# Products of zeros on TensorE ahead of the first work of a hybrid layer

### What does this kernel compute?

```python
x = x + mamba(layernorm(x))     # d_inner 256, 4 heads, state 64, convolution of 4 taps
x = x + moe(layernorm(x))       # 1 shared and 8 experts 128->512->128, the best 2 of 8 gated
x = x + attention(layernorm(x)) # 16 heads of 8, latent keys and values, causal
x = x + moe(layernorm(x))

# start of mamba
xz = h @ in_proj_w.T
x, z = split(xz, 2)
x = silu(conv1d(x, conv_w, 4 taps, depthwise) + conv_b)
dt = softplus(x @ dt_w.T + dt_b); B = x @ B_w.T; C = x @ C_w.T
```

### What was edited?

Ten products of zeros (128x128 by 512 columns, bfloat16) go ahead of the two turned tiles, as soon as the memset of the zeros is done; five of 256 columns go between the turned tiles and the wait for the first weights. All write bank 7 of PSUM, which is not read until it has been written anew. Nothing else is touched.

```diff
-            def keep_clock(n, bank):
+            def keep_clock(n, bank, cols=512):
                 for _ in range(n):
-                    pe.matmul(PS[:, bank, :], still[:, 0:P], still[:, :], start=True, stop=True)
+                    pe.matmul(PS[:, bank, 0:cols], still[:, 0:P], still[:, 0:cols], start=True, stop=True)
 
             def mamba_pe():
+                pe.wait_ge(s_zero, 1)
+                keep_clock(10, 7)
                 pe.wait_ge(s_ident, 1)
                 for c in range(C):
                     pe.wait_ge(s_xn, c + 1)
                     pe.transpose(PS[:, c, 0:P], xn[:, c, :], eye).then_inc(s_xn_ps, 1)
+                keep_clock(5, 7, 256)
                 pe.wait_ge(s_front, 2 * 16)
```

### Where does the old version spend its time?

How to read it: one execution, slowest core, us unless ns; L and a number is a source line. 1 busy time by engine, 2 the same in 40 slices (tenths; PEclk the granted TensorE clock), 3 DMA queues, 4 the chain that set the end, 5 groups by cost and what they waited for, 6 DMA issues and landing times.

```text
span 116.5 us, 2334 instructions; the slowest of 8 cores (113.3 to 116.5 us)
## 1 busy us (share of the span) xinstructions
PE 105.2 (90%) x817; PEld 88.4 (76%) x817; DVE 79.5 (68%) x225; ACT 79.8 (69%) x178; POOL 46.3 (40%) x70
## 2 busy tenths in 40 slices
PE   0259989999999999999999879999989999999992
PEld 0147868977799999999854546667549999999991
DVE  2528069977568645999765689872583895897781
ACT  2540577666889999999435895777178897777720
POOL 6259307999401889999300176444000000000000
PEclk9999999999999999999999999999999999999999
DMA  2998006668273082000000000000000005400001
GB/s 49 135 246 307 1 0 196 196 220 238 82 214 128 15 267 87 0 8 0 0 0 0 0 3 0 6 0 0 6 0 0 0 3 176 193 0 0 0 0 45
DMA packets 2939, 8.20 MB, mean 70 GB/s; under 512 B 592, under 2 KB 1008, under 8 KB 2928
## 3 DMA queue, kind: packets, MB, share of 16 engines
q1 hardware_dynamic: 2624, 7.80, 21.9%
q10 hardware_dynamic: 304, 0.27, 1.2%
HBM read 7.91 MB, written 0.15 MB: 69 GB/s over the span
## 4 chain that ended last, share of the span: by engine, by line
PE 77%; DVE 7%; ACT 5%; DMA 5%; issue 2%; DVEq 1%; ACTq 1%; POOL 0%
PE PS L862 8%; PE PS L896 8%; PE PS L867 7%; PE PS L897 7%; PE PS L898 7%; PE PS L863 7%; DMA front_s<-front_w 5%; PE PS L712 3%; PE PS L965 3%; PE PS L1069 3%; PE PS L1050 2%; PE PS L1040 2%; PE PS L1015 1%; PE PS L732 1%; PE PS L694 1%
## 5 line engine op out<-in xcount | busy, mean ns | idle before, releaser
L1305 DVE TENSOR_TENSOR h_lo<-PS,h_hi 128x512 fp32r<-128x512 f32 x34 | 23.2, 686 | 10.2 <-ACT PS L563 9.8
L345 POOL TENSOR_TENSOR w_lo<-raw,w_hi 128x512 fp32r<-128x512 f32 x18 | 22.9, 1291 | 13.5 <-ACT w_hi L490 13.5
L562 ACT ACTIVATE h_hi<-PS 128x512 fp32r<-128x512 f32 (+1 forms) x38 | 22.6, 595 | 4.6 <-PE PS L867 4.6
L563 ACT ACTIVATE PS<-PS 128x512 f32<-128x512 f32 x34 | 21.1, 619 | 0.0
L862 PE MATMUL PS<-XH,w_hi 128*128 128x256 f32 x72 | 20.4, 284 | 0.5 <-DVE XH L1297 0.4
L896 PE MATMUL PS<-h_hi,w_hi 128*128 128x256 f32 x72 | 20.4, 283 | 0.0
L867 PE MATMUL PS<-XL,w_hi 128*128 128x256 f32 x72 | 20.3, 282 | 0.0
L897 PE MATMUL PS<-h_hi,w_lo 128*128 128x256 f32 x72 | 20.1, 280 | 0.0
L898 PE MATMUL PS<-h_lo,w_hi 128*128 128x256 f32 x72 | 20.1, 279 | 0.0
L863 PE MATMUL PS<-XH,w_lo 128*128 128x256 f32 x72 | 20.0, 279 | 0.0
L862 PEld LDWEIGHTS PS<-XH,w_hi 128*128 128x128 f32 x72 | 13.5, 188 | 0.8 <-DVE XH L1297 0.8
(11 more groups left out here) (232 smaller groups left out, 200.8 us busy)
## 6 DMA issues: line engine op xcount, KB each, us to landing
raw<-moe_w SPq DMA_DIRECT2D x9, 512.0 KB, 4.5
gates_b<-gates_d SPq DMA_DIRECT2D x2, 768.0 KB, 5.2
mamba_s<-mamba_w SPq DMA_DIRECT2D x1, 662.0 KB, 6.9
gates_b<-gates_d SPq DMA_DIRECT2D x2, 256.0 KB, 3.6
front_s<-front_w SPq DMA_DIRECT2D x1, 131.0 KB, 3.4
front_s<-front_w ACTq DMA_DIRECT2D x1, 131.0 KB, 5.6
X<-x SPq DMA_DIRECT2D x1, 64.0 KB, 2.3
X<-x ACTq DMA_DIRECT2D x1, 64.0 KB, 2.8
```

The lines of the kernel that those rows point to most:

```text
L345: pool.tensor_tensor(w_lo[:, k, part, :], raw[:, k, part, :], w_hi[:, k, part, :].bitcast(F32), ALU.subtract).then_inc(s_w_lo, 1)
L562: act.activation(h_hi[:, n % RING, cols], PS[:, n % RING, cols], ACT.Silu)
L563: act.activation(whole(n, cols), PS[:, n % RING, cols], ACT.Silu).then_inc(m_hi[m], 1)
L1305: dve.tensor_tensor(h_lo[:, n % RING, cols], whole(n, cols), h_hi[:, n % RING, cols].bitcast(F32), ALU.subtract).then_inc(m_lo[m], 1)
```

### How long did it take before?

| | us |
|---|---|
| time, median of 3 runs | 117.56 (117.37 to 118.06) |
| profiled execution, span of the slowest core (core 0) | 116.5 |
| spans of cores 0 to 7 | 116.5, 113.3, 116.2, 114.3, 115.5, 116.0, 114.3, 115.5 |
| first tap transpose (L703) of cores 0 to 7 starts at | 7.08, 5.47, 6.51, 5.62, 6.03, 6.69, 6.06, 7.21 |
| transposes of the decays (L739) of cores 0 to 7 start at | 17.10, 13.94, 16.61, 14.93, 15.83, 16.35, 14.95, 16.07 |
| TensorE busy, of the span of core 0 | 105.2 (90%) |
| core 0: the memset of the zeros | 0.93 to 1.20 |
| core 0: the two turned input tiles on TensorE | 5.11 to 5.89 |
| core 0, ScalarE: first silu, silu of the gate, table load after it | from 12.72, from 13.69 (0.60), from 14.30 (1.28) |

### What happened to the run time?

Change in run time: +8.3%.

The changed kernel took 127.37 us (median of 5 executions, 127.01 to 127.55), the kernel before 117.56 (117.37 to 118.06 in four; a fifth took 127.42). The ratio is 1.083, 95% interval 1.073 to 1.092: slower by 8%. Slow executions can't be left out here: in each of the five with the change some cores ran at a granted TensorE clock of about 0.81 for most of the program, and that is the outcome to be explained.

What follows compares the result with a forecast made beforehand. The late cores set the time, their chain waiting for first weights, then running through a slow TensorE. Core 0 saves 2.55 us, late cores 1.5 to 2.6, so the time falls by about 2.4 to 115.2 us, range 114.6 to 116.4.

Steps and rivals of the forecast that it cites:

- The early part: Core 0, first weights to decays: TensorE at full rate before the weights saves 2.55 us; L739 starts at 14.5, not 17.10.
- the path that was forecast: Core 0's convolution: TensorE's L712 ends at 10.1, VectorE's part last at about 10.7, gate's silu starts at 11.1 instead of 13.69.
- moves along: All work behind L739, the transposes of the decays, shifts earlier unchanged; core 1 starts L739 3.16 us earlier, span 3.2 shorter.
- The mis-sized term: Late cores, which set the time: all gain 1.5 to 2.6 us, the last to get weights keeps the end; about 2.4 less.
- The rival that was named: Start: speed-up misses the weights or is lost idling, zeros delay an early core up to 1 us: 118.2 us; slower, chance 0.02.

### Why was the prediction wrong?

**The early part came out as forecast, though not by the path that was forecast.** The prediction said that TensorE works at half rate until well into the first products, and that zeros from 1.20 us on would bring full rate before the first weights. It forecast about 7.4 us from the tap transposes to the transposes of the decays (7.08 to 14.5). It was 7.56 us on core 0 with the change (6.10 to 13.66) against 10.02 before (7.08 to 17.10). The four cores that kept their clock ended at 113.0 to 114.1 us, the slowest core before at 116.5. The path inside the stretch was not the forecast one. VectorE's convolution was to end last, behind a TensorE that took 1.7 us for its part; TensorE took 1.97 us, and the first silu waited for it, while VectorE's part (8.05 to 9.57 us) was done before that silu was over. That the sum still fitted is luck in this detail.

```profile
9.45 0.47 ACT L503 ACTIVATE xs_t<-PS,front_s 128x256 f32<-128x256 f32 x1 [2.46 <-PE PS L715]
```

**The step that failed is that everything behind that stretch "moves along".** It holds only if TensorE's rate stays as it was. With the change, real products run at full rate from 6 to 7 us on beside the first weight transfers, and at 11 to 13 us the granted clock of one or more pairs of cores falls from 1.00 to 0.81, to the end of the program. A core that loses it takes 125 us instead of 113 to 115. That is the main cause of the 127.37 us: on a chip where the change ran with and without a fall, its executions took 127.57 us (median) with one and 116.89 without, so the fall costs 10.7 us, against about 0.9 won. Of 26 executions with the change 22 had such a fall; of 39 of the kernel before whose clocks were recorded, 3.

What shows that the fall hangs on this start: with the change kept and only the two first 512 KB expert transfers put off past the first stage (and ScalarE's rounding behind its copies), none of 6 executions had a fall, on a chip where 9 of 13 had it with the change alone (about 1 in 130 by luck); TensorE's work up to 14 us was the same. With the same zeros, and 24 more, ahead of the real work, none of 7 had one, where 8 of 8 had it with the change; so it is not the zeros' own load. With five short products of zeros alone 7 of 8 had a fall, and in the profiled one the pair that fell was the only one in which both cores ran the whole convolution at full rate (1.98 and 1.97 us, against 2.43 to 3.29 on the others). That is one profile, and full rate alone is not enough: in a profiled execution of the change in which no core fell, all eight took 1.97 us. With the whole start moved 6 us later the fall came 6 us later (18 to 19 us), so it hangs on the work and not on the time since launch.

The Trainium skill, page "TensorE: Matmul & The Clock Gate", section "Seeing it yourself", puts such a level of 13/16 down to a limit on the peak current of a die, which depends on the data. The measured 0.81 agrees with it, and so does the absence of a fall in some 6 us of zeros at full rate; that pairs fell and not whole dies differs, and there the measurement decides. By that page a fall would have been likely in the kernel before as well, since eight cores work densely there too; it came in 3 of 39. No current was measured in any run, so the limit itself is an inference.

**What stays open.** With the real work behind 24 more products of zeros and the two transfers moved to run beside it, no pair fell in 6 executions, although 365 GB/s ran beside full-rate products from 12 to 14 us. Whether the longer stretch of zeros at full rate saved the clock, or the shorter overlap (some 3 us instead of 5), or that GpSimd's own work was over by then, was not told apart; a pair that fell with five short products alone had an overlap of some 3 us too. Nor is it known which pairs fall: in one execution fallen and unfallen pairs had the same products at the same rate beside transfers of the same size. Taking the transfers away was enough to stop the falls; transfers beside full-rate products were not enough to bring them in every case. Why the same kernel falls in 8 of 8 executions on one chip and 9 of 13 on another is open as well. And no variant that kept the clock was a gain: real work 5 us later, or the transfers put off, or both moved, took 121.5 to 123.4 us (medians) against 117.6 to 118.1 of the kernel before beside them.

**The size was off too, even where the clock held.** Four executions without a fall took 116.48 to 117.08 us, ratio 0.993 (0.989 to 0.996) to the kernel before: about 0.9 us won, not 2.4. The mis-sized term is that of the core that sets the end. The forecast carried core 0's saving of 2.5 us over to the slowest core of every execution. But most cores sped up in the midst of the convolution already before (core 1: 8.47 us from tap transposes to decays, against 7.6 with the change, 0.9 won). The mean span of the eight cores in executions without a fall went from 115.1 to 113.95 us, and the slowest of the eight from 116.06 to 115.1. The slowest core can also be slow for another reason: in the profiled execution without a fall it was core 5 (114.8 us), one of the earliest at the decays (13.75 us); its VectorE waited 1.2 us for the broadcast of the gates (a transfer), a wait that no core shows in the profile of the kernel before:

```profile
DVE gy L1358 <- DMA gates_b<-gates_d: 1.2, 1, 1.2
```

**The rival that was named was the wrong one.** The way to a slower kernel was said to be a speed-up that comes too late, 118.2 us. It came in time on all eight cores (tap transposes in 0.60 to 0.65 us, before 1.11 to 1.12); the danger lay in its coming early.

### What carries over to other kernels?

Bringing TensorE to full rate earlier also changes what runs beside it: where real products at full rate meet the first burst of weight transfers on all eight cores, look at the granted clock of every core in many executions, not at one profile. A saving of 1 or 2 us ahead of 100 us of TensorE-bound work is worth less than nothing if it raises the chance of 0.81 for the rest. Taking the transfers out of that stretch, or putting the real work behind them, kept the clock here, but left the kernel 4 to 5 us slower than the one before; and a gain at the start of one core is not the gain of the slowest of eight.

### What did the runs show of the hardware that was not expected?

- A third level of the granted clock, 0.81, on two neighbouring cores (0,1), (2,3), (4,5) or (6,7) at a time: in all 114 executions whose cores were recorded both cores of a pair had a mean under 0.9 or neither. In every profiled execution it held to the end of the program once it came. In four other executions, two of them of the kernel before, five pairs had means of 0.87 to 0.98 on both cores, so there it came later or did not last; none of these was profiled.
- In the profiles it comes at 11 to 13 us (18 to 19 with the start moved 6 us), some 4 to 6 us after real products first ran at full rate, and a core that has it takes 125 us instead of 113 to 115.
- Five products of 256 columns of zeros (1.27 us on TensorE) raised the share of executions with a fall from 2 of 11 to 7 of 8.
- Half rate in the trace is seen in the durations alone: the granted clock read 1.00 in the first 12 us of the kernel before, while the same shape took 1.11 us and later 0.65. The fall to 0.81, and half rate after an idle stretch (0.54 in 20 to 22 us with the transfers put off), are shown by the granted clock itself.
